# A mixture-of-experts transformer layer: each token through its two experts only, by way of DRAM, instead of through all eight

## The chip, the cores and the metric

The kernel runs on one core of one Trainium2 chip. A core has five engines that run side by side: TensorE (PE in the profile, with its weight loads listed apart as PEld), VectorE (DVE), ScalarE (ACT), GpSimd (POOL) and SyncE (SP, which here only issues transfers). They meet at semaphores, and each engine executes its own instructions in the order in which they are written. The metric is the time of one execution in microseconds (us); lower is better.

## The reference

The input is 4 batches of 512 tokens with 128 channels. One layer is an attention and a feed-forward part (FFN), each with a LayerNorm before it, one after it, and a residual:

```
x = x + layernorm(attn(layernorm(x)))
x = x + layernorm(ffn(layernorm(x)))

attn: q, k, v = x @ Wqkv, 16 heads of 8 channels
      q, k = rms_norm(q) * q_scale, rms_norm(k) * k_scale
      softmax(q k^T / sqrt(8)) @ v, heads joined, @ Wproj + bproj
ffn:  y = rmsnorm(x) * rms_w
      logits = y @ gate_w.T; vals, idx = top_k(logits, 2); w = softmax(vals)
      h = silu(y @ W1[e]) * (y @ W2[e])         # e of 8 experts, 352 hidden
      x + sum over the two chosen e of w_e * (h @ W3[e])
```

Only two of the eight experts have a weight other than zero for a token.

## The kernel before

A batch is 4 token tiles of 128. Attention works in 16 units per batch: unit u is group g = u // 4 of four heads and key tile m = u % 4. `scores` makes four matmuls (one per head, in four row groups of TensorE), `exps` takes the exponential on ScalarE from PSUM into `probs`, and `weighted` multiplies by v and a column of ones. Two score banks are in turn when an FFN runs beside the attention (`exps` then makes four instructions of 128x512, L774), four when it runs alone (two of 128x1024, L764).

The FFN works in 24 slots per batch, one for each expert and each third of its 352 hidden channels (128, 128 and 96 rows), always for all 512 tokens. A slot is: `expand` twice (up and gate), each three f16 matmuls of 512 columns, since values and weights are split into a high and a low f16 part (L633 to L635); `tanh` on ScalarE (L781); two multiplications on VectorE (`hidden`, L1135 and L1141); the high part of the product on VectorE or ScalarE (L1146, L791) and the low part on GpSimd (L452); `contract`, twelve f16 matmuls of 128 columns (L646), two slots later; and after every third slot `combine` adds the expert's result times its routing weight (L1159), which is zero for six experts of eight.

Batches are staggered: in one stage of 24 slots run the attention of batch b (units in slots 0 to 15), the FFN of batch b-1 and the preparation of batch b+1 (LayerNorm, qkv, norms of q and k by Newton steps on VectorE, transposes of q and k through TensorE). The stages in the middle are one hardware loop; the first (attention alone) and the last (FFN alone) are written out. What stands in which slot is fixed by tables of slot numbers, and every engine walks the same slots in order, so the order of the work is written by hand. The output of a batch goes to DRAM by one transfer (L399); no other transfer runs after the loads at the start.

## Time and profile before

| what | us |
|---|---|
| median of 3 runs | 445.25 (444.69 to 446.8) |
| span of the profiled execution, first to last instruction | 443.4 |
| PE busy | 373.8 (84%) |
| DVE busy | 346.3 (78%) |
| ACT busy | 282.7 (64%) |
| POOL busy | 153.1 (35%) |
| first exponential begins | 29.03 |
| attention of batch 0 alone | 29 to 84 |
| three stages with attention and FFN | 84 to 374 |
| FFN of batch 3 alone, and the end | 374 to 443 |

The profiled execution has no time beside its span on record; its span is 1.9 us under the median of the runs. Busy time is a share of the span: an engine can be busy and yet not what the others wait for, so the stages are read one by one. Matmul records overlap, since matmuls are pipelined: the distance between two starts is what one costs in a row, not its mean duration.

### The profile page before, as it was taken

To read this page: it belongs to the slowest core of one execution; us is meant where nothing else is said; L and a number is where in the kernel's file an instruction comes from. 1 tells how busy PE (TensorE), PEld (TensorE's weight loads), DVE (VectorE), ACT (ScalarE), POOL (GpSimd) and SP (SyncE) were. 2 spreads that over 40 slices of the span, in tenths; PEclk is the share of its full clock that TensorE was granted. 3 is DMA by queue.
4 is the path that set the end of the run, shared out by engine and by line. 5 is a ranking of instruction groups with operands and counts; after the bars stand their busy time and mean duration, and the time that the engine had idled before them with its cause. 6 is when DMAs were issued, how large, how long until landed. Compare 5 with 4: busy or idle time off the path is not lost. (4 is left out here: it accounts for less than half of the span.)

```text
span 443.4 us, 9012 instructions
## 1 busy us (share of the span) xinstructions
PE 373.8 (84%) x2968; PEld 185.4 (42%) x2968; DVE 346.3 (78%) x939; ACT 282.7 (64%) x456; POOL 153.1 (35%) x156
## 2 busy tenths in 40 slices
PE   7178886699999997758999998699999997968981
PEld 6042213434443454413443455333444454535650
DVE  3969974669489799859679889889556589898874
ACT  2269896487777657644777775768777645434550
POOL 3126002132333346222333235533333255544551
PEclk9779999899999999997999999989999999999995
DMA  8800000000000000000000000000000000000000
GB/s 266 267 1 0 1 1 0 1 1 1 2 1 2 2 2 0 1 26 1 0 0 1 0 0 1 0 8 18 1 0 2 2 1 0 2 0 25 3 1 24
DMA packets 8391, 7.42 MB, mean 17 GB/s; under 512 B 416, under 2 KB 8096, under 8 KB 8096
## 3 DMA queue, kind: packets, MB, share of 16 engines
q1 hardware_dynamic: 8352, 6.95, 5.1%
q8 instruction: 18, 0.29, 0.2%
q14 instruction: 21, 0.17, 0.1%
HBM read 5.90 MB, written 1.05 MB: 16 GB/s over the span
## 5 line engine op out<-in xcount | busy, mean ns | idle before, releaser
L452 POOL TENSOR_TENSOR hid_lo<-hid,hid_hi 128x512 f16<-128x512 f32 (+1 forms) x96 | 116.0, 1209 | 194.6 <-DVE hid_hi L1146 125.9
L774 ACT ACTIVATE probs<-bank,shift 128x512 f32<-128x512 f32 x192 | 121.5, 684 | 48.0 <-PE bank L606 47.1
L1135 DVE SCALAR_TENSOR_TENSOR act<-th,bank 128x512 f32<-128x512 f32 (+1 forms) x96 | 65.4, 681 | 46.3 <-ACT th L781 44.5
L633 PE MATMUL bank<-yT,w_hi 128*128 128x512 f16 (+3 forms) x192 | 75.5, 393 | 17.9 <-DVE hid L1141 15.0
L781 ACT ACTIVATE th<-bank 128x512 f32<-128x512 f32 (+1 forms) x96 | 57.0, 594 | 37.6 <-PE bank L635 37.2
L646 PE MATMUL bank<-w_hi,hid_hi 128*128 128x128 f16 (+1 forms) x384 | 70.2, 221 | 10.1 <-POOL hid_lo L452 8.4
L635 PE MATMUL bank<-yT,w_lo 128*128 128x512 f16 (+3 forms) x192 | 74.0, 386 | 0.0
L634 PE MATMUL bank<-yT,w_hi 128*128 128x512 f16 (+3 forms) x192 | 74.0, 386 | 0.0
L618 PE MATMUL bank<-probs,v_ext 128*32 128x512 f32 x512 | 69.0, 611 | 1.0 <-ACT probs L764 0.6
L646 PE MATMUL bank<-w_hi,hid_lo 128*128 128x128 f16 (+1 forms) x384 | 69.7, 220 | 0.0
L646 PE MATMUL bank<-w_lo,hid_hi 128*128 128x128 f16 (+1 forms) x384 | 69.7, 220 | 0.0
L1141 DVE TENSOR_TENSOR hid<-act,bank 128x512 f32<-128x512 f32 (+1 forms) x96 | 65.8, 685 | 3.3
L646 PEld LDWEIGHTS bank<-w_hi,hid_hi 128*128 128x128 f16 (+1 forms) x384 | 37.5, 98 | 59.2 <-issue 26.6
L606 PE MATMUL bank<-qkT 32*128 32x512 f16 x256 | 52.3, 390 | 5.1 <-ACT probs L764 4.5
L633 PEld LDWEIGHTS bank<-yT,w_hi 128*128 128x128 f16 (+1 forms) x192 | 20.3, 106 | 48.5 <-DVE hid L1141 25.6
L646 PEld LDWEIGHTS bank<-w_lo,hid_hi 128*128 128x128 f16 (+1 forms) x384 | 37.7, 98 | 2.9
L646 PEld LDWEIGHTS bank<-w_hi,hid_lo 128*128 128x128 f16 (+1 forms) x384 | 37.7, 98 | 0.0
L791 ACT ACTIVATE hid_hi<-hid 128x512 f16<-128x512 f32 (+1 forms) x48 | 29.9, 623 | 9.1 <-DVE hid L1141 8.8
L606 PEld LDWEIGHTS bank<-qkT 32*128 32x128 f16 x256 | 13.4, 91 | 50.5 <-issue 16.8
L764 ACT ACTIVATE probs<-bank,shift 128x1024 f32<-128x1024 f32 x32 | 33.5, 1123 | 1.5 <-PE bank L606 1.4
L635 PEld LDWEIGHTS bank<-yT,w_lo 128*128 128x128 f16 (+1 forms) x192 | 20.6, 108 | 21.8 <-issue 1.3
L1159 DVE SCALAR_TENSOR_TENSOR acc<-bank,route,acc 128x128 f32<-128x128 f32 x84 | 23.6, 343 | 2.8 <-PE bank L646 2.8
(141 smaller groups left out, 445.5 us busy)
## 6 DMA issues: line engine op xcount, KB each, us to landing
w_raw<-in_w1T SPq DMA_DIRECT2D x1, 1408.0 KB, 7.1
w_raw<-in_w2T SPq DMA_DIRECT2D x1, 1408.0 KB, 10.2
w_raw<-in_w3T SPq DMA_DIRECT2D x2, 512.0 KB, 12.2
out_dram<-result SPq DMA_DIRECT2D x4, 256.0 KB, 2.3
stream<-in_x SPq DMA_DIRECT2D x1, 768.0 KB, 5.7
w_raw<-in_w3T SPq DMA_DIRECT2D x1, 384.0 KB, 9.7
stream<-in_x SPq DMA_DIRECT2D x1, 256.0 KB, 2.6
wqkv_sb<-in_wqkv SPq DMA_DIRECT2D x1, 192.0 KB, 2.9
```

The lines of the kernel that those rows point to most:

```text
L452: pool.tensor_tensor(hid_lo[0:rows, k % HR, :], hid[0:rows, k % HR, :], hid_hi[0:rows, k % HR, :], ALU.subtract).then_inc(s_lo, 1)
L606: pe.matmul(banks[n % len(banks)][:, :], qkT[r, G + g, m * P:(m + 1) * P], qkT[r, g, :], start=True, stop=True).then_inc(s_qk, 1)
L618: ins = pe.matmul(o_bank[32 * j:32 * j + 32, :], v_ext[:, m * H + 4 * g + j, :], probs[:, (4 * u + j) % PR, :], start=m == 0, stop=m == T - 1,
L633: pe.matmul(dst[0:rows, :], hi, y_b[:, 0:N], start=True, stop=False)
L634: pe.matmul(dst[0:rows, :], hi, y_b[:, N:2 * N], start=False, stop=False)
L635: pe.matmul(dst[0:rows, :], lo, y_b[:, 0:N], start=False, stop=True).then_inc(done, 1)
L646: ins = pe.matmul(banks[e % len(banks)][:, t * C:(t + 1) * C], h[0:rows, k % HR, t * P:(t + 1) * P], w[0:rows, e, i, :], start=i == 0 and ...
L764: act.activation(probs[:, n % PR:n % PR + 2, :], groups[2 * pair][:, :, :], ACT.Exp, bias=shift[:, :]).then_inc(s_exp, 2)
L774: act.activation(probs[:, n % PR, :], banks[n % len(banks)][:, :], ACT.Exp, bias=shift[:, :]).then_inc(s_exp, 1)
L781: act.activation(th[0:rows, k % 2, :], up_banks[k % 2][0:rows, :], ACT.Tanh, scale=0.5).then_inc(s_tanh, 1)
L1135: v.scalar_tensor_tensor(out=act2[0:rows, k % 2, :], in0=th[0:rows, k % 2, :], scalar=1.0, in1=up_banks[k % 2][0:rows, :], op0=ALU.add, op ...
L1141: v.tensor_tensor(hid[0:rows, k % HR, :], act2[0:rows, k % 2, :], banks[k % len(banks)][0:rows, :], ALU.mult).then_inc(s_hid, 1)
```

## The change

The attention, the FFN and the transfers are all written anew on one time axis without a loop. There are 16 slots per stage, one for each unit, and `SLOTS` = 115 in all. Batch b has its attention in slots 16b to 16b+15, its post-processing (projection, LayerNorms, router) in the next 16, and its FFN tiles in slots 16b+30 to 16b+44 (`LAG` = 14). The tiles of a batch now are 15 groups of 128 rows; a row is one token for one of its two experts, and all rows of a tile belong to one expert.

- VectorE works out for every token and choice a row number (`choose`, `rows_of`), by counting with small matmuls (`rank`), and for every tile its expert (`tile_e`).
- GpSimd scatters the rows of y, high and low f16 parts together, into a DRAM tensor by eight indirect transfers of 128 rows (`send`, slot 11). SyncE reads them back transposed in three transfers (`rows_in`, slot 13).
- TensorE loads a tile's expert number into a register (`value_load`) and addresses the weights by it. A tile takes 18 f16 matmuls of 128 columns (`expand`) and three f32 ones (`contract`).
- The results are copied to SBUF on VectorE (`evacuate`), stored to DRAM in four transfers (`rows_out`) and gathered again by eight indirect transfers (`fetch`, slot 14). VectorE adds the two rows of each token with their weights (`combine`).
- Up and gate have one PSUM bank each instead of two and one, and the contraction writes into the last quarter of the gate bank. Tanh and the products have 128x384 elements.
- The four score banks are one buffer: a unit's four heads are one exponential of 128x2048, and the next unit's scores wait for it.
- qkv is made from centred tokens and not from normalised ones; 1/std goes to v and to the epsilon of the q and k norms. The last LayerNorm's centring is put into W3 (`centre_w3`).
- From batch 1 on, q and k are transposed by SyncE's transfers (`stack_in`), not through TensorE.

TensorE around one FFN slot of the loop before: the end of a contraction, then up and gate of a slot.

```order
L646 MATMUL bank<-w_hi,hid_lo 128x128
L633 MATMUL bank<-yT,w_hi 128x512 [waits act_done]
L634 MATMUL bank<-yT,w_hi 128x512
L635 MATMUL bank<-yT,w_lo 128x512
L631 REGISTER_ALU
L633 MATMUL bank<-yT,w_hi 128x512 [waits hid_done]
L634 MATMUL bank<-yT,w_hi 128x512
L635 MATMUL bank<-yT,w_lo 128x512
L646 MATMUL bank<-w_hi,hid_hi 128x128 [waits hid_low]
```

TensorE in one FFN tile of the change (`room` holds the transposed rows of y, `w_sb` is W3): the contraction of the tile before, then the register load, then the beginning of up.

```order
L581 ISA [waits hid_done]
L581 MATMUL up_gate<-w_sb,hid 128x128
L581 ISA
L581 MATMUL up_gate<-w_sb,hid 128x128
L581 ISA
L581 MATMUL up_gate<-w_sb,hid 128x128
L624 TENSOR_LOAD tile_e
L624 ISA x2
L572 ISA [waits act_done]
L572 MATMUL up_gate<-room,w_hi 128x128 x2
L572 REGISTER_ALU
L572 MATMUL up_gate<-room,w_lo 128x128
```

Before, a contraction waits for a product two slots old, and up and gate of a new slot stand ahead of it. Now the contraction of tile i-1, which waits for that tile's product, stands ahead of the load and of up and gate of tile i, and register instructions stand between the matmuls.

GpSimd in the loop before: the low parts of the products, one for each slot, and the power for the last LayerNorm.

```order
L336 REGISTER_ALU
L452 TENSOR_TENSOR hid_lo<-hid,hid_hi 128x512 [waits hid_high_act]
L336 REGISTER_ALU
L452 TENSOR_TENSOR hid_lo<-hid,hid_hi 96x512 [waits hid_high_act]
L431 TENSOR_TENSOR f_rstd<-f_var,neg_half 128x4 [waits final_var]
```

GpSimd late in the third stage of the change: the scatter of batch 1 and behind it the gather of batch 0 (`room` takes the fetched rows here), then the same power.

```order
L409 DMA y_rows<-y_split,row_no 1920x256 [waits ysT1_in,ysT0_in,ysT2_in,y_ready,rows_ready]
L409 DMA y_rows<-y_split,row_no 1920x256 x7
L421 DMA room<-o_rows,row_no 128x128 [waits weights_split,o_rows_stored]
L421 DMA room<-o_rows,row_no 128x128 x7
L370 TENSOR_TENSOR f_rstd<-f_var,neg_half 128x4 [waits final_var]
```

The queue of GpSimd holds no product of the FFN any more, and sixteen indirect transfers a batch instead; the gather stands behind the next batch's scatter.

SyncE in the same stage of the change (before, it issued nothing in a stage but the one store of a finished batch):

```order
L319 DMA o_rows<-o_tiles 128x4x128 [waits evacuated]
L312 DMA_TRANSPOSE room<-y_rows 128x2x640 [waits rows_sent]
L312 DMA_TRANSPOSE room<-y_rows 128x2x640 x2
L319 DMA o_rows<-o_tiles 128x3x128 [waits evacuated]
L319 DMA o_rows<-o_tiles 128x4x128 [waits fetched,evacuated]
```

The last store of one batch's results stands behind the transposing reads of the next batch, which wait for its scatter to land.

The diff, cut to its core (functions of the same name are replaced whole):

```diff
-TILES = E * len(PARTS)
-SLOTS = TILES
+TILES = K * N // P + E - 1
+ROWS = TILES * P
+LAG = 14
+SLOTS = UNITS * (B + 1) + LAG + TILES + 6
+def tile_at(g):
+    b, i = divmod(g - UNITS - LAG, UNITS)
+    return (b, i) if 0 <= b < B and i < TILES else None
...
+            def rows_in(b):
+                sp.wait_ge(s_sent, 16 * K * T * (b + 1))
...
+                for c in range(CHUNKS):
+                    r = slice(c * CHUNK_TILES * P, (c + 1) * CHUNK_TILES * P)
+                    sp.dma_start_transpose(ysT[:, b % 2, :, r], y_rows[r, :]).then_inc(s_ysT[c], 16)
+            def rows_out(b, j):
+                sp.wait_ge(s_evac, TILES * b + min(4 * j + 4, TILES))
...
+            def send(b):
...
+                for t in range(T):
+                    for k in range(K):
+                        pool.indirect_dma_start(
+                            y_rows, bass.IndirectOffsetOnAxis(row_no[:, b % 2, t, k:k + 1], 0),
+                            y_split[:, t, :, :].rearrange("p s c -> p (s c)"), None).then_inc(s_sent, 16)
+            def fetch(b):
+                pool.wait_ge(s_stored, 16 * STORES * (b + 1))
...
+            def scores(b, u):
+                if b * UNITS + u > 0:
+                    pe.wait_ge(s_exp, b * UNITS + u)
...
+            def expand(b, i, which, e):
+                n = b * TILES + i
+                if n > 0:
+                    pe.wait_ge((s_act, s_evac)[which], n)
+                for c, (first_row, rows) in enumerate(PARTS):
+                    at = bass.ds(e * DE + first_row, rows)
+                    dst = ug_ps[0:rows, which, c * P:(c + 1) * P]
+                    for s, (w, y) in enumerate(((w_hi, 0), (w_hi, 1), (w_lo, 0))):
+                        ins = pe.matmul(dst, w[:, which, at], ysT[:, b % 2, y, i * P:(i + 1) * P],
+                                        start=c == 0 and s == 0, stop=s == 2, skip_group_check=True)
+            def contract(b, i, e):
+                pe.wait_ge(s_hid, n + 1)
+                for c, (first_row, rows) in enumerate(PARTS):
+                    w3 = w3_sb[0:rows, bass.ds(e, 1), c, :].rearrange("p a c -> p (a c)")
+                    ins = pe.matmul(ug_ps[:, 1, W:W + C], hid[0:rows, n % HR, c * P:(c + 1) * P], w3,
...
+            for g in range(SLOTS):
+                p, s, att, post, prep = stage(g)
+                if att is not None:
+                    scores(att, s)
+                for name, b in uses_at(g, False):
+                    misc_use(name, b)
+                if 0 < g <= B * UNITS:
+                    weighted(*divmod(g - 1, UNITS))
+                now, then = tile_at(g), tile_at(g - 1)
+                if then is not None:
+                    contract(*then, expert.pop(then))
+                if now is not None:
...
+                    expert[now] = pe.value_load(tile_e[0:1, b % 2, i:i + 1], min_val=0, max_val=E - 1)
+                    expand(b, i, 0, expert[now])
+                    expand(b, i, 1, expert[now])
...
+            def exps(b, u):
+                act.activation(probs[:, u % 2, :, :], scores_ps[:, :, :], ACT.Exp,
+                               bias=shift[:, :]).then_inc(s_exp, 1)
...
+                if done is not None:
+                    evacuate(*done)
+                if now is not None:
+                    hidden_act(*now)
...
+                if now is not None:
+                    hidden(*now)
```

## Rows read from the trace of the kernel before

**Rows 1.** The page, part 1: busy time, share and instructions of each engine.

```profile
PE 373.8 (84%) x2968; PEld 185.4 (42%) x2968; DVE 346.3 (78%) x939; ACT 282.7 (64%) x456; POOL 153.1 (35%) x156
```

**Rows 2.** Windows by stage: from:to, length, busy (instructions), clock, DMA share, GB/s.

```profile
37.00:84.00 47.00, 35.55 (x264) 14.77 (x264) 36.01 (x90) 36.82 (x45) 7.38 (x11) 1.00 0.00 1
84.00:180.00 96.00, 89.79 (x696) 41.73 (x694) 77.78 (x208) 69.61 (x118) 34.21 (x33) 0.98 0.01 2
277.00:374.00 97.00, 88.64 (x717) 42.21 (x715) 72.73 (x208) 66.83 (x117) 36.80 (x33) 0.98 0.01 4
374.00:434.00 60.00, 51.81 (x483) 32.05 (x482) 51.94 (x135) 28.83 (x51) 30.08 (x27) 1.00 0.02 6
```

**Rows 3.** The chain that ended last, FFN alone: start, us, what.

```profile
407.98 0.67 PE bank L646 x12
...
409.95 0.67 PE bank L646 x12
```

**Rows 4.** Groups of instructions: tanh, the two products, the copy of qkv.

```profile
L781 ACT ACTIVATE th<-bank 128x512 f32<-128x512 f32 (+1 forms) x96 | 57.0, 594 | 37.6 <-PE bank L635 37.2
L1135 DVE SCALAR_TENSOR_TENSOR act<-th,bank 128x512 f32<-128x512 f32 (+1 forms) x96 | 65.4, 681 | 46.3 <-ACT th L781 44.5
L1141 DVE TENSOR_TENSOR hid<-act,bank 128x512 f32<-128x512 f32 (+1 forms) x96 | 65.8, 685 | 3.3
...
L722 ACT ACTIVATE qkv<-bank 128x384 f32<-128x384 f32 x16 | 7.9, 495 | 7.6 <-PE bank L546 7.5
```

**Rows 5.** Timeline, attention: start, us, engine, line, op, count [idle before].

```profile
29.03 10.16 ACT L764 ACTIVATE probs<-bank,shift 128x1024 f32<-128x1024 f32 x10 [0.94 <-PE bank L606]
...
33.53 1.06 PE L618 MATMUL bank<-probs,v_ext 128*32 128x512 f32 x8
...
49.63 0.40 PE L606 MATMUL bank<-qkT 32*128 32x512 f16 x4
...
191.37 1.27 ACT L774 ACTIVATE probs<-bank,shift 128x512 f32<-128x512 f32 x2 [0.29 <-PE bank L606]
```

**Rows 6.** TensorE's sequencer, one line: duration ns min/median/max.

```profile
L643 PEldq EVENT_SEMAPHORE  x16: 51/51/51, 296.4 to 427.5; - x16
L643 PEldq ALU_OP  x14: 32/32/32, 107.0 to 283.0; - x14
```

**Rows 7.** ScalarE's table load, from the groups.

```profile
L716 ACT ACT_TABLE_LOAD x1 | 1.3, 1283 | 0.7 <-PEq L1294 0.7
```

**Rows 8.** Timeline: an issue, a preparation's ends, f32 matmuls, a power and its user.

```profile
2.25 0.43 SPq L383 DMA_DIRECT2D ks_sb<-in_k_scale  x1
...
14.45 0.23 DVE L962 TENSOR_SCALAR msq<-ssq 128x128 f32<-128x128 f32 x1
...
23.01 1.23 DVE L1018 TENSOR_TENSOR stack<-kw,stack 128x1024 f16<-128x1024 f32 x1
...
73.21 1.05 PE L578 MATMUL bank<-wproj_c,attnT 128*128 128x128 f32 x8
...
75.95 1.01 POOL L431 TENSOR_TENSOR p_rstd<-p_var,neg_half 128x4 f32<-128x4 f32 x1 [5.47 <-DVE p_var L912]
77.00 1.12 DVE L1050 SCALAR_TENSOR_TENSOR stream<-bank,p_rstd,stream 128x128 f32<-128x128 f32 x4 [1.13 <-POOL p_rstd L431]
```

**Rows 9.** Transfers: KB each, median us from issue to landing.

```profile
w_raw<-in_w1T SPq DMA_DIRECT2D x1, 1408.0 KB, 7.1
...
out_dram<-result SPq DMA_DIRECT2D x4, 256.0 KB, 2.3
```

**Rows 10.** Windows of 4 us, columns as in rows 2.

```profile
176.00:180.00 4.00, 2.47 (x28) 1.61 (x26) 3.88 (x11) 2.94 (x7) 2.04 (x2) 1.00 0.00 0
...
196.00:200.00 4.00, 0.00 (x0) 0.00 (x0) 0.96 (x8) 0.00 (x0) 0.00 (x0) 0.75 0.02 6
200.00:204.00 4.00, 2.71 (x9) 0.59 (x13) 3.81 (x15) 0.68 (x2) 0.78 (x1) 0.50 0.01 2
```

1465 lines of the change are left out of this document (707 added, 758 removed).

## The prediction

> **What bounds the kernel now.** I read the windows by stage first, then the chain of waits, then the timeline of one slot in each kind of stage. The page's busy shares alone name TensorE, with 84% [rows 1]. By stage [rows 2] that holds where attention and FFN run together: TensorE is busy 89.8 of 96 us, VectorE 78, ScalarE 70. With the attention alone nobody is above 80% (ScalarE 36.8 of 47). With the FFN alone the chain consists of TensorE, at 1.97 us from one contraction to the next (409.95 - 407.98, [rows 3]). The reader is to see there that 12 matmuls of 128 columns take 0.67 us, 0.056 each, so that six of 512 columns take the other 1.30, 0.216 each. A batch's FFN is 24 x 1.97 = 47 us of TensorE, and the three stages of 96 us carry it together with the attention. So the change cuts what bounds 290 of 443 us. The question is what the waits in its place cost.
>
> **What it removes and adds on TensorE.** Columns first. Before, a batch's FFN has 24 x (6 x 512 + 12 x 128). Now it has 15 tiles of 18 x 128 f16 columns, 18 x 0.056 = 1.0 us, and three f32 matmuls of 128 columns. Eight f32 records take 1.05 us with a last one of 0.27 [rows 8], 0.11 apart, and there are two records to a matmul: 0.66 us. That is 15 x 1.66 = 25 us, 22 less per batch. To it come register instructions, 6 + 6 for up and gate and 3 in the contraction, at 0.03 to 0.05 us [rows 6], partly behind queued matmuls: I take 0.2 for up and gate together and 0.1 for the contraction. And one load of a register from SBUF per tile, which no row shows. From below it costs as much as a register instruction, 0.05; from above ScalarE's table load, 1.28 [rows 7], since that too fetches before the engine can go on. The middle is 0.65, and I take that for want of a nearer row; it starts when the contraction's matmuls are handed over, so 0.4 of it is seen.
>
> The Trainium skill ("DMA: Bandwidth & Descriptors", section on latency and other measured facts) gives about 600 ns as the floor of a tensor load. No row here shows it; with 0.6 for 0.65 the sum below would be 3 us less, over 60 tiles.
>
> **FFN alone, per tile.** Before, the work was pipelined two slots deep and TensorE alone paced it. Now a tile is one chain, since the next tile's up stands behind the contraction that waits for this tile's product: up 0.6 (half of 1.0 + 0.2), until it is visible 0.2, tanh of 384 columns 0.5 (the copy of 384 is 0.495, [rows 4]), two products of 384 columns at 0.55 each (0.68 for 512 with a start of about 0.15), three hops of 0.03, the contraction 0.76, the load 0.4: 3.65 us. Gate (0.6) and the evacuation hide beside tanh and the products. A batch of 15 tiles is 55 us where 47 stood: TensorE's gain is eaten by the chain. Slots 64 to 92 hold 28 tiles: 102 us. In slots 64 to 79 VectorE's post-processing of batch 3 stands between the products. It has up to 3 or 4 us in a slot where 1.8 hide (the router, the LayerNorm of x, the combination), 15 us over with the transport below.
>
> **Attention alone, slots 0 to 29.** Exponentials: two of 512 take 1.27, ten of 1024 take 10.16 [rows 5], so 512 columns more cost 0.38 and one of 2048 takes 1.02 + 0.76 = 1.78 us, against 2.54 for four. But the four banks are one buffer: scores 0.4 and two hops of 0.11 do not overlap with it. A unit takes 2.4 us, where two pairs of banks gave 2.03. 16 units are 38, and copies on ScalarE of 0.6 that do not fit the 0.6 us between exponentials, and VectorE's splitting of the weights, add 6: 44. In slots 16 to 29 VectorE has a batch's post-processing and a preparation, about 38 us, so 3.0 a slot: 42. The first exponential I leave at 29: a wait for GpSimd's power (1.0, [rows 8]) goes, more loads compete at the start. The projection and the transposes between 70 and 84 us, now exposed, become hidden; that is the gain of this part: 86 us hold 30 slots, of which 16 are batch 0's.
>
> **Both together, slots 30 to 63.** TensorE per slot: scores 0.32, weighted 1.0 (1.06 with its tail, [rows 5]), transposes and qkv on average 0.65, contraction 0.76, load 0.4, up and gate 1.2: 4.35, I take 4.4, so 34 x 4.4 = 150. The chain of 3.65 fits beside it, but VectorE's preparation now stands between a tile's two products, from 14.45 to 24.24 us in the trace [rows 8] and 3.4 for the squares, 13 us in six slots, of which 0.8 a slot hides: +9 once. The post-processing adds 9 over two stages, the transport 6, two slots without a tile give 3 back: 171.
>
> **The way through DRAM.** For a tile to begin in slot 14, the scatter begins in slot 11. Eight indirect transfers are issued one after another by GpSimd. No row shows one. From below an issue is 0.43 [rows 8], from above a landing of 2.3 each [rows 9]. The nearest row is GpSimd's smallest operation, 1.01 [rows 8], and I take 1.1: 9 us, landing 2, the first transposing read 3 (a plain landing 2.3, from above 7.1, what 1408 KB take, [rows 9]). That is 14 us against three slots: 9 of attention alone, so 6 stall at slot 30 with TensorE's queue standing; 13 later, where 1 to 3 stall. The gather too is 9 + 2 behind a store of 2.3, with two slots for it. After the last tile nothing hides it: contraction, copy and store 4, gather 11, combination and moments 4, power 1, last addition 1.3, store 2.3: 23 us, where before the last combination to the end took some 12.
>
> **Sum.** 29 + 44 + 42 + 6 + 171 + 102 + 15 + 23 = 432 for the span, 443.4 before. The median of the runs was 1.9 above its span, so **434 us** against 445.25, 2.5% less. A gain of 22 x 4 us of TensorE work leaves 11.
>
> **Rivals.**
> *Loads and registers are nearly free.* The register instructions take 32 to 51 ns and matmuls are queued; nothing in the trace shows them delaying a matmul. Against it: a load must return before an address is known. Without the 0.4 and the 0.1 to 0.2: 60 tiles x 0.45 less, 407 us.
> *The load is dear (slower than before).* Each tile's load stands on the chain, with nothing queued behind it that could run. At 1.28 and not overlapped it adds 0.88 x 60 = 53: 487. From 0.2 above my value, so from a load of 0.85 us, the kernel is slower than before.
> *The transport is late.* If an indirect transfer takes 2.3 rather than 1.1, a leg of eight is 10 us longer, with five exposures (four first tiles and the last gather), less a slack of some 10: 474. From 1.4 on it is no gain. SyncE's order makes it worse, as the last store waits for the next scatter. For it: nothing in this trace has such transfers; against it: the queues are empty otherwise.
> *TensorE's clock falls.* With the FFN alone TensorE would work 2.3 of 3.65 us. The trace has the clock at 1.00 with 2.47 of 4 us busy, and at 0.50 (1.2 GHz instead of 2.4) after 4 us of nothing [rows 10]. If it stays at the lower level in the 28 tiles, up and contraction take 1.26 longer on the chain: 469. The Trainium skill ("TensorE: Matmul & The Clock Gate") says that the default is throttled and activity releases it; by that rule this case is open, and by the rows it is unlikely, but for the 6 us stall.
>
> **Chances.** Forecast 0.48, with its own range of 415 to 452 (the load from 0.4 to 0.9, transfers from 0.9 to 1.3): faster 0.33, same 0.05, slower 0.10. Free loads 0.22, all faster. Dear loads 0.12, late transport 0.12, lower clock 0.06, all slower. Within 0.5% (2.2 us) is no change that a measurement of this kernel can tell. So faster 0.55, same 0.05, slower 0.40. The range is 396 to 484: below, free loads and quick transfers together; above, nearly the dear load.
>
> **What would show it.** In the timeline of the FFN alone: 3.65 us between two contractions, and TensorE idle in front of up, for the load, by 0.4 us. Among the waits: TensorE's up for the transposing read at the first tile of each batch, longest (6) at the first. One exponential per unit of 1.8 us, 2.4 apart early on. On GpSimd indirect transfers of 1.1 each. VectorE's busy time falls from 346 to about 250 while the waits grow. Wrong it would be if the slots with attention take over 5 us, or if the FFN alone takes under 3 or over 4.5.

## The result and the profile after

The changed kernel takes 465.25 us (median of 4 runs, 463.44 to 466.28), the kernel before took 446.02 us in the same comparison: a ratio on record of 1.0418, 95% interval 1.0374 to 1.0462 (the two medians alone would give 1.043). It is 4.2% slower, where 434 us and 2.5% faster were forecast. The profiled execution has a span of 461.7 us.

The page of the changed kernel, its busy shares and the slices (columns as in [rows 1]):

```profile
span 461.7 us, 7731 instructions
...
PE 309.7 (67%) x2528; PEld 189.2 (41%) x2528; DVE 231.8 (50%) x725; ACT 189.0 (41%) x194; POOL 130.4 (28%) x152
...
PE   4516925777587887799919999946797763766500
...
PEclk9556886999789999879969999986767755798955
```

TensorE fell from 84% [rows 1] to 67% and VectorE's busy time from 346 us to 232, yet the span grew. Over the whole run no engine bounds the kernel any more: it waits. A slice is 11.5 us. The low digits of its TensorE row are the 1 in the third slice (23 to 35 us, before the first exponential), the 2 in the sixth (58 to 69), the 1 in the 21st (231 to 242), the 4 in the 27th (300 to 312) and the 3 in the 34th (381 to 392), and in or just behind each of them the granted clock goes down. The windows of the changed kernel in the stages of [rows 2] put numbers to that (busy us of each engine, granted clock, DMA share, GB/s):

```profile
39.00:95.00 56.00, 35.07 (x220) 9.23 (x216) 35.23 (x62) 38.97 (x33) 10.78 (x14) 0.85 0.13 19
...
146.00:228.00 82.00, 71.16 (x647) 43.42 (x646) 46.79 (x144) 47.42 (x47) 20.92 (x23) 0.94 0.24 45
...
305.00:391.00 86.00, 54.67 (x425) 46.64 (x424) 41.60 (x152) 9.66 (x20) 28.44 (x30) 0.68 0.18 43
```

Only the second of these, attention and FFN together, has TensorE near its limit (71 of 82). Slots 0 to 15 (first line) keep no engine above 70%.

The stretches of the forecast's sum against the measured ones, read from the starts of the exponentials and tanhs (first exponential 39.3, slot 16 at 95.5, slot 30 at 141.0, slot 64 at 302.4 by TensorE's first matmul in it, end of the last tanh, slot 92, at 434.9):

| stretch | forecast | measured | difference |
|---|---|---|---|
| up to the first exponential | 29 | 39.3 | +10.3 |
| slots 0 to 15 | 44 | 56.2 | +12.2 |
| slots 16 to 29 | 42 | 45.5 | +3.5 |
| slots 30 to 63, stall at 30 included | 177 | 161.4 | -15.6 |
| slots 64 to 92 | 117 | 132.5 | +15.5 |
| tail | 23 | 26.8 | +3.8 |
| sum | 432 | 461.7 | +29.7 |

**The start.** VectorE's first operation and what ScalarE does before it can work, from timelines of the changed kernel (start, us, engine, line, operation, idle before and its releaser):

```profile
12.07 0.87 DVE L785 BATCH_NORM_STATS2 stats<-stream 128x6 f32<-128x128 f32 x4 [12.07 <-DMA stream<-in_x]
...
1.72 9.45 ACTq L635 DMA_DIRECT2D w_sb<-in_w3T  x3
11.20 1.28 ACT L638 ACT_TABLE_LOAD   x1 [11.20 <-issue]
```

x is there at 12.07 us; in the trace of before VectorE begins at 3.43. SyncE issued the loads of the FFN weights then, behind its others; ScalarE now issues these 4.2 MB from 0.8 us on, beside SyncE's x. The first 256 KB of x take 11.2 us to land and not 2.6, and ScalarE itself is held by its own issues until 11.2. The Trainium skill ("DMA: Bandwidth & Descriptors", section on issuing engines that are not separate queues) says that transfers started by different engines run on the same DMA engines and interleave; the trace agrees, 11.2 for 2.6 us.

**The hole in slot 6.** ScalarE's timeline:

```profile
58.99 1.97 ACT L674 ACTIVATE probs<-scores,shift 128x2048 f32<-128x2048 f32 x1 [0.50 <-PE scores L547]
68.72 1.15 ACT L665 ACTIVATE stack<-qn 128x512 f16<-128x512 f32 x2 [7.76 <-DVE qn L858]
...
71.20 1.95 ACT L674 ACTIVATE probs<-scores,shift 128x2048 f32<-128x2048 f32 x1
```

The pitch of the exponentials is 2.47 us and then once 12.2. In batch 0 VectorE's preparation of batch 1 begins in slot 5 (`first_slot`) and makes `qn` in slot 9, but ScalarE has its copies of `qn` in slot 6 of every stage, and waits for it with the exponentials of slots 7 to 9 behind it.

**The gather.** GpSimd's first and last of the eight gathering transfers at slot 48, then VectorE's timeline there:

```profile
225.14 0.98 POOL L421 DMA_INDIRECT room<-o_rows,row_no  x1 [9.61 <-DMA o_rows<-o_tiles]
...
233.93 0.94 POOL L421 DMA_INDIRECT room<-o_rows,row_no  x1 [0.30 <-issue]
```

```profile
228.58 0.56 DVE L1015 TENSOR_TENSOR hid<-act,up_gate 128x384 f32<-128x384 f32 x1
236.45 1.14 DVE L1031 SCALAR_TENSOR_TENSOR room<-room,w_top,xin 128x128 f32<-128x128 f32 x4 [7.32 <-DMA room<-o_rows,row_no]
...
240.49 0.54 DVE L1006 SCALAR_TENSOR_TENSOR act<-th,up_gate 128x384 f32<-128x384 f32 x1
```

An indirect transfer takes 0.96 us and 0.30 until the next: 1.26. Eight of them last 10 us and the last lands 2.5 us after its start, so the combination of batch 0 can begin at 236.45. What stands ahead of the first, SyncE's timeline and VectorE's last evacuation of the batch:

```profile
216.81 5.31 SPq L312 DMA_TRANSPOSE room<-y_rows  x3
222.16 0.58 SPq L319 DMA_DIRECT2D o_rows<-o_tiles  x1
```

```profile
221.11 0.29 DVE L1024 COPY o_tiles<-up_gate 128x128 f32<-128x128 f32 x1 [1.24 <-PE up_gate L581]
```

The last store of the rows stands behind the three transposing reads of the next batch, but that costs little: the rows are complete at 221.40 and the store goes out at 222.16, 0.8 us later (0.0 in the two batches behind it, 295.60 and 295.63, 369.13 and 369.16). From the complete rows to the last gathered one it is 15.1 us (221.40 to 236.45): 0.8 until the store, 3.0 until the gather starts, 8.8 until its last transfer starts, 2.5 until that has landed. VectorE is at the combination after 7.7 us (229.14).

The combination is the first thing in VectorE's slot 48, so from 229.1 to 240.5 no product is made: 7.3 us of waiting and 4 of the combination itself. The wait list of VectorE for the whole run shows that this is not once:

```profile
DVE room L1031 <- DMA room<-o_rows,row_no: 35.3, 4, 13.7
```

The fourth wait, 13.7, is at the end of the program; the other three make 21.6. Slots 48, 64 and 80 each last 12.9 to 13.9 us instead of 3.7, some 10 too long.

**The FFN-alone tile.** The chain of waits through two tiles (start, us, what):

```profile
404.22 0.56 DVE act L1006
...
404.81 0.56 DVE hid L1015
...
405.50 0.93 PE up_gate L581 x6
406.43 0.17 issue
406.61 0.85 PE up_gate L572 x9
...
407.48 0.50 ACT th L689
```

From act to act it is 3.78 us (404.22 to 408.00); the forecast's chain had 3.65. TensorE, which ran at 1.97 us a slot and waited for nobody [rows 3], now has 1.8 of 3.8 on this chain (contraction and up), and none of it overlaps with what the other engines do for this tile.

### The profile page after: what moved, and what is told of

Read it like the earlier page. It is cut to its first block, busy times and chain, and to the rows that moved or that the text cites. A ratio compares the mean times of both kernels' runs of the same rounds, so it can differ in the third digit from the quotient of the medians.

```text
span 461.7 us, 7731 instructions
## 1 busy us (share of the span) xinstructions
PE 309.7 (67%) x2528; PEld 189.2 (41%) x2528; DVE 231.8 (50%) x725; ACT 189.0 (41%) x194; POOL 130.4 (28%) x152
## 4 chain that ended last, share of the span: by engine, by line
PE 24%; DVE 14%; issue 13%; POOL 12%; DMA 6%; ACT 3%; SPq 1%; POOLq 0%; DVEq 0%; ACTq 0%
PE up_gate L572 10%; PE up_gate L581 8%; POOL room L421 6%; DVE hid L1015 3%; POOL y_rows L409 3%; DVE act L1006 3%; ACT th L689 2%; PE o_acc L559 2%; DMA o_rows<-o_tiles 2%; DMA room<-o_rows,row_no 2%; SPq L312 1%; PE misc L479 1%; PE scores L547 1%; DMA y_rows<-y_split,row_no 1%; DMA room<-y_rows 1%
## 5 line engine op out<-in xcount | busy, mean ns | idle before, releaser
L674 ACT ACTIVATE probs<-scores,shift 128x2048 f32<-128x2048 f32 x64 | 125.9, 1967 | 62.2 <-PE scores L547 61.6
L572 PE MATMUL up_gate<-room,w_hi 128*128 128x128 f16 x720 | 96.4, 246 | 39.2 <-DVE o_tiles L1024 34.0
L572 PEld LDWEIGHTS up_gate<-room,w_hi 128*128 x720 | 60.5, 119 | 60.1 <-issue 48.9
L581 PE MATMUL up_gate<-w_sb,hid 128*128 x360 | 64.0, 321 | 31.1 <-DVE hid L1015 30.9
L572 PE MATMUL up_gate<-room,w_lo 128*128 128x128 f16 x360 | 84.7, 241 | 0.0
L581 PEld LDWEIGHTS up_gate<-w_sb,hid 128*128 128x128 f32 x360 | 51.5, 215 | 64.5 <-issue 64.5
L559 PE MATMUL o_acc<-probs,v_ext 128*32 128x512 f32 x512 | 73.5, 648 | 0.4 <-ACT oT L682 0.4
L1006 DVE SCALAR_TENSOR_TENSOR act<-th,up_gate 128x384 f32<-128x384 f32 x60 | 33.2, 553 | 58.9 <-ACT th L689 58.9
L572 PEld LDWEIGHTS up_gate<-room,w_lo 128*128 x360 | 43.0, 119 | 0.5
L1015 DVE TENSOR_TENSOR hid<-act,up_gate 128x384 f32<-128x384 f32 x60 | 33.2, 553 | 8.4 <-DVE act L1006 4.9
```

What stands on the lines that cost most here:

```text
L559: ins = pe.matmul(o_ps[32 * j:32 * j + 32, 0, :], v_ext[:, b % 2, m * H + 4 * g + j, :], probs[:, u % 2, j, :], start=m == 0, stop=m == T - 1,
L572: ins = pe.matmul(dst, w[:, which, at], ysT[:, b % 2, y, i * P:(i + 1) * P], start=c == 0 and s == 0, stop=s == 2, skip_group_check=True)
L581: ins = pe.matmul(ug_ps[:, 1, W:W + C], hid[0:rows, n % HR, c * P:(c + 1) * P], w3, start=c == 0, stop=c == len(PARTS) - 1, skip_group_che ...
L674: act.activation(probs[:, u % 2, :, :], scores_ps[:, :, :], ACT.Exp, bias=shift[:, :]).then_inc(s_exp, 1)
L1006: v.scalar_tensor_tensor(out=act2[:, n % 2, :], in0=th[:, n % 2, :], scalar=1.0, in1=ug_ps[:, 0, 0:W], op0=ALU.add, op1=ALU.mult).then_inc ...
L1015: v.tensor_tensor(hid[:, n % HR, :], act2[:, n % 2, :], ug_ps[:, 1, 0:W], ALU.mult).then_inc(s_hid, 1)
```

## The experiments

Each ratio is against the kernel before on the same chip, which took 447.1 to 448.3 us there. A difference from the changed kernel (1.0418) is taken between ratios, times 448; with intervals of 0.2 to 0.7 points on either side and 0.4 for the changed kernel, under 3 us is no difference, and for runs 5, 8 and 10 to 13 under 4.

**1. The weight loads.** ScalarE's five loads move behind SyncE's others:

```diff
             sp.dma_start(gw[:, :], gate_wT).then_inc(s_attn_w, 16)
+            sp.dma_start(w_raw[:, 0, :], w1T).then_inc(s_ffn_w, 16)
+            sp.dma_start(w_raw[:, 1, :], w2T).then_inc(s_ffn_w, 16)
...
-            act.dma_start(w_raw[:, 0, :], w1T).then_inc(s_ffn_w, 16)
...
```

> The three FFN weight loads go back to the end of SyncE's loads, as in the kernel before, instead of being issued by ScalarE at 0.8 us. Theory (the loads of 4.2 MB delay x from 2.6 to 11.2 us and ScalarE's table load to 11.2): the first exponential moves from 39.3 to about 30, the whole is 8 to 10 us shorter, 456 instead of 465. Rival (the later start is made up for, since VectorE's splitting of the weights and TensorE's clock set the pace of batch 0): the first exponential is earlier but the exponential of slot 16 stays at 95 to 96, and the time at 463 to 466.

459.35 us, ratio 1.0251 (1.0228 to 1.0275): 7.5 less. x is there at 3.85 us, the first exponential at 31.6, that of slot 16 at 88.7 where it was 95.5. The rival falls. Of the 10.3 us over the forecast 2.6 remain at the first exponential, and VectorE's and GpSimd's timelines of this run show a loss of that size:

```profile
3.85 0.87 DVE L785 BATCH_NORM_STATS2 stats<-stream 128x6 f32<-128x128 f32 x4 [3.85 <-DMA stream<-in_x]
...
5.17 1.52 DVE L797 TENSOR_SCALAR var_eps<-moments 128x4 f32<-128x4 f32 x1
5.25 3.58 DVE L1057 TENSOR_SCALAR xc<-stream,moments 128x128 f32<-128x128 f32 x4
```

```profile
3.16 3.50 POOL L367 MEMSET v_ext<- 128x4096 f32 x1
...
6.95 1.74 POOL L370 MEMSET o_tiles<- 128x1920 f32 x1
```

An operation on 4 columns takes 1.52 us where the changed kernel has 0.17, and is over when GpSimd's fill of `v_ext` is. The four behind it, which centre the tokens (`xc`), take 3.58 us where the changed kernel has 0.86, and are over at 8.83, 0.1 us behind the fill of `o_tiles`; TensorE's first transposes wait for them. In the changed kernel x came after these fills. The Trainium skill ("SBUF — State Buffer", section on who interferes with whom) says that a tensor_scalar of VectorE in a two-port mode and an operation of GpSimd keep each other out for the whole instruction; these rows agree in their times, but whether the operations ran in such a mode no row shows. No run has the fills elsewhere, so the share of this in the 2.6 us is not shown.

**2. The high parts.**

```diff
-                if s == 6 and prep is not None:
+                if s == (10 if p == 0 else 6) and prep is not None:
                     high_parts(prep)
```

> In batch 0 ScalarE copies the high parts of batch 1 in slot 10, after VectorE has made qn in slot 9, instead of in slot 6; nothing else is moved. Theory (ScalarE's in-order wait is the 12 us hole between the exponentials of slots 6 and 7): the pitch there falls from 12.2 to under 3.5 us, the exponential of slot 16 comes at 84 to 87 instead of 95.5, the time is 9 to 12 us less, 455. Rival (VectorE's preparation of batch 1 is the limit, the hole only moves to slot 10 or 11, or to slot 16, which waits for the transposes): under 3 us less.

459.64 us, 1.0235 (1.0207 to 1.0262): 8 less. The exponentials of slots 6 and 7 are 2.5 us apart, slot 16 comes at 89.1 (95.5). Of the 10 us of the hole, 6.4 remain won at slot 16; the rest went into slots 9 to 12, whose pitches are now 2.5 to 4.3, where VectorE's preparation and ScalarE's copies for it stand. The expectation of 9 to 12 us, with slot 16 at 84 to 87, was a little too high, and its theory held.

**3. The combination later.**

```diff
-                if s == 0 and 0 <= p - 3 < B:
+                if s == 4 and 0 <= p - 3 < B:
                     combine(p - 3)
...
-                if s == 2 and 0 <= p - 3 < B:
+                if s == 7 and 0 <= p - 3 < B:
                     finish(p - 3)
```

> The combination of a batch's fetched rows is moved from the top of slot 0 of a stage to slot 4, its power to slot 5, its last addition to slot 7 and the store to slot 8. Theory (the gather's 11 us stand in VectorE's queue at slots 48, 64 and 80 and stop everything): the three holes of 12 to 14 us go, each to under 2; 25 to 32 us less, 435. If the clock of TensorE falls only because of the holes, the FFN-alone tiles between slots 65 and 78 also go from 4.4 to 3.8 us and the gain is 32 to 38. Rival (the hole only moves: scatter, reads and gathers share one queue order, and the next stage waits for them somewhere else, such as TensorE for the transposing reads): under 10 us less.

The power, the last addition and the store behind it move along. 447.19 us, 0.9971 (0.9952 to 0.9991): 20 less, by itself all that the change had lost, and 5 short of the 25 to 32 expected. VectorE's wait for the gathered rows is down to the one at the end (13.8). The three holes went, and a part came back in another shape, in the chain at slot 52:

```profile
246.85 1.15 DVE room L1031 x4
...
248.02 1.15 DVE acc L1031 x4
...
253.42 0.29 DVE o_tiles L1024
```

Here the combination (4 us) and the LayerNorm of x stand in one slot in front of the evacuation and of act: 6.6 us (246.85 to 253.42).

**4. Constant expert numbers.**

```diff
-                    expert[now] = pe.value_load(tile_e[0:1, b % 2, i:i + 1], min_val=0, max_val=E - 1)
+                    expert[now] = i % E
```

> The expert number of each tile is a constant (tile number modulo 8) and not loaded into a register, so up, gate and the contraction have fixed addresses; this leaves out the look-up of the expert, and the FFN uses other experts' weights. Theory (the load is 0.3 + 0.15 us and partly hidden): 0.3 to 0.4 us less per FFN-alone tile, 3.4 instead of 3.75 to 3.8, and 10 to 20 us less over 60 tiles. Rival (dynamic addressing is what made the change slower: besides the load each of 39 matmul operands pays): over 0.8 us less per tile, 40 us or more, 425.

The kernel leaves the look-up out, so its FFN uses other experts' weights and its result is another. 445.96 us, 0.9936 (0.9914 to 0.9957): 21.6 less, 0.36 for each of 60 tiles. The FFN-alone tile is 3.2 us (401.56 to 404.76 between two tanhs), 0.58 less than 3.78. So the load with all register instructions costs 0.58 where nothing hides it. The forecast's 0.5 to 0.6 for both was right, neither free nor dear; the theory here, 0.3 to 0.4 a tile and 10 to 20 in all, was a little low. TensorE's sequencer, in the changed kernel, has the load itself (duration in ns, min/median/max):

```profile
L624 PEldq TENSOR_LOAD <-tile_e x60: 295/302/488, 144.0 to 432.6; - x60
```

The Trainium skill ("DMA: Bandwidth & Descriptors", section on latency) gives about 600 ns as the floor of such a load. Its record here lasts 302 ns in the median; the measurement decides.

**5. The load ahead of the contraction.**

```diff
+                if now is not None:
...
+                    expert[now] = pe.value_load(tile_e[0:1, b % 2, i:i + 1], min_val=0, max_val=E - 1)
                 if then is not None:
                     contract(*then, expert.pop(then))
...
-                    expert[now] = pe.value_load(tile_e[0:1, b % 2, i:i + 1], min_val=0, max_val=E - 1)
```

> TensorE loads the expert number of the next tile before the contraction of the last one, while it waits for hid, instead of behind it; nothing else. Theory (constant expert numbers gave 20 us less because the load of 0.30 + 0.15 us stood on the chain of each tile): nearly all of this comes back, FFN-alone tile 3.3 instead of 3.75, 15 to 20 us less, 448. Rival (it is the dynamic addressing of the matmuls that costs, register instructions per operand): FFN-alone tile stays at 3.6 or more, under 7 us less.

452.8 us, 1.0134 (1.0062 to 1.0207): 12.7 less where 15 to 20 were expected, FFN-alone tile 3.28 as expected. In the slots with FFN alone nearly all of the load's price comes back by issuing it while TensorE waits for hid; the dynamic addresses themselves are nearly free (3.28 against 3.2).

**6. More work for TensorE.**

```diff
                     expand(b, i, 1, expert[now])
+                    if g >= B * UNITS + 1:
+                        for _ in range(8):
+                            pe.transpose(scores_ps[:, 0, 0:P], ident[:, :], ident[:, :])
```

> In the 28 FFN-alone slots TensorE does eight more f32 transposes of the identity (128 columns, about 0.9 us at full clock) into an idle PSUM bank behind gate, in time in which it waits for hid; all else is the same. Theory (the granted clock of 0.5 to 0.6 between 336 and 384 us comes from little work on TensorE, and costs 0.6 us per tile): the clock there goes to 0.9 or more, tiles fall from 4.4 to 3.8, and in all 5 to 10 us less. Rival (the pace there comes from VectorE's post-processing; the clock does not matter): no change within 2 us, or 5 to 10 us more if the transposes reach into the contraction's start.

465.35 us, 1.0377 (1.0325 to 1.0429): within what can be told. Windows of the FFN-alone slots, first of the changed kernel, then of this one:

```profile
330.00:378.00 48.00, 37.47 (x289) 32.23 (x288) 23.00 (x82) 6.61 (x14) 19.26 (x21) 0.68 0.23 54
```

```profile
333.00:381.00 48.00, 39.43 (x378) 33.35 (x377) 23.68 (x86) 6.60 (x14) 18.75 (x20) 0.96 0.26 52
```

The clock rises from 0.68 to 0.96, and slots 65 to 80 last 59.6 us here and 59.4 there (from tanh to tanh). But the clock is not without effect. Two tiles of the changed kernel, from tanh to tanh, at either level:

```profile
374.35:378.80 4.45, 3.53 (x24) 3.04 (x22) 1.11 (x2) 0.49 (x1) 3.50 (x4) 0.50 0.23 63
411.21:414.95 3.74, 2.49 (x27) 1.93 (x25) 1.40 (x3) 0.49 (x1) 0.00 (x0) 1.00 0.24 70
```

A tile at the lower level takes 4.45 us and not 3.78, 0.67 more, and the changed kernel has some seven of its 28 there. The pitches of slots 65 to 91, without the three at which a hole or the first tile of the last batch stands, add up to 98.2 us in the changed kernel and 94.1 here: the lower clock cost 4 us. This run gives 3 of them back at slot 78, where the first tile of the last batch comes 6.9 us after the one before and not 3.8, since TensorE waits 3.0 for the transposing reads; why they were late was not looked into.

**7. Preparation and post-processing behind the products.** VectorE's order in a slot:

```diff
+                if s == 6 and post is not None:
+                    post_y(post)
+                if done is not None:
+                    evacuate(*done)
+                if now is not None:
+                    hidden_act(*now)
+                if now is not None:
+                    hidden(*now)
                 if post is not None:
...
-                if done is not None:
-                    evacuate(*done)
-                if now is not None:
-                    hidden_act(*now)
                 if prep is not None:
...
-                if now is not None:
-                    hidden(*now)
```

> VectorE makes a tile's two products (act, hid) and the evacuation first in each slot; the preparation of the next batch and the post-processing, which stood before or between them, come behind them (except yn in slot 6, for which ScalarE waits). Theory (in slots 30 to 63 the chain up, tanh, act, hid, contraction sets the pace, and 3.0 us of VectorE's preparation stands inside it in six slots of each of two stages, up to 3 us of post-processing in others): the 34 slots fall from 161 to about 140 us, the time is 15 to 25 less, 445. Rival (TensorE's 4.35 us of work per slot sets the pace, and the post-processing, now later, holds the copies of ScalarE up): under 6 us less, possibly more than before.

480.67 us, 1.0715 (1.0684 to 1.0747): 13 more, and both theories fall. VectorE's and TensorE's timelines around slot 41:

```profile
198.81 0.19 DVE L950 TENSOR_TENSOR mask<-hot 128x32 f16<-128x32 f32 x1
199.15 0.18 PE L523 MATMUL misc<-mask,before 128*128 128x32 f16 x1 [2.67 <-DVE mask L950]
...
205.52 0.19 DVE L965 SCALAR_TENSOR_TENSOR place<-first,misc 128x32 f32<-128x32 f32 x1
...
205.76 0.66 PE L479 MATMUL misc<-ident,oT 128*128 128x128 f32 x4 [1.86 <-DVE place L965]
```

The mask is made behind hid of slot 40, and TensorE's `rank` waits for it at the head of slot 41 with that tile's contraction behind it; the next transposes wait for `place` in the same manner. Slots 40 to 42 together last 18.6 us instead of 14.6.

**8. Only the preparation behind the second product.**

```diff
                 if now is not None:
                     hidden_act(*now)
+                if now is not None:
+                    hidden(*now)
                 if prep is not None:
...
-                if now is not None:
-                    hidden(*now)
```

> Only VectorE's preparation of the next batch moves from between a tile's two products to behind the second; the post-processing and the routing stay where they are. Moving both had cost 14 us. Theory (in a one-deep chain VectorE's work hides only between hid and the next act, where 2 us of TensorE and ScalarE stand, and nothing hides between act and hid; the loss came from the routing, whose mask TensorE's rank waits for at the head of the next slot): 3 to 8 us less than the changed kernel. Rival (work behind hid stands before the evacuation and the next act all the same): within 2 us of it.

458.18 us, 1.0241 (1.0189 to 1.0293): 7.9 less. So the reason holds for work that nobody waits for in the next slot, and what run 7 lost came with the post-processing. Its two waits above are the part that the rows show, 4.6, 4.6 and 3.1 us in its three stages; the rest of it is not split further.

**9. Four edits together.** Those of runs 1 and 2, the combination in slot 2 behind the products, and SyncE's store before the reads:

```diff
-                if s == 13 and post is not None:
-                    rows_in(post)
                 done = tile_at(g - 1)
                 if done is not None and (done[1] % 4 == 3 or done[1] == TILES - 1):
                     rows_out(done[0], done[1] // 4)
+                if s == 13 and post is not None:
+                    rows_in(post)
```

> Four edits together: weight loads behind SyncE's others; high parts in slot 10 of batch 0; the combination in slot 2 of its stage behind the two products (power in slot 3, last addition in slot 5, store in slot 6); SyncE stores the last rows before it issues the transposing reads. Theory (the four waits are in series, so their prices add): 8 + 8 + 25 to 30 = 41 to 46 us less than the changed kernel, 420. The moved combination alone had given 20, since in slot 4 it stood with the first addition in front of the products for 7 us; in slot 2 behind them it should give 27 or more. Rival (the prices overlap, or the gather is not in by slot 2 when SyncE's store comes late): 430 or more.

444.56 us, 0.9925 (0.9898 to 0.9951): 22 less, where the prices of runs 1 to 3 make 36. SyncE's order, which had not been run by itself, is where the rest goes (SyncE's timeline, TensorE's, and TensorE's wait list):

```profile
206.84 0.36 SPq L324 DMA_DIRECT2D o_rows<-o_tiles  x1
...
207.24 5.09 SPq L317 DMA_TRANSPOSE room<-y_rows  x3
...
212.55 0.28 PE L577 MATMUL up_gate<-room,w_hi 128*128 128x128 f16 x2 [4.30 <-DMA room<-y_rows]
```

```profile
PE up_gate L577 <- DMA room<-y_rows: 14.8, 3, 5.6
```

The store has to wait for the last evacuation, and the reads, now behind it, come late for the first tile of the next batch: from the last tanh of a batch to the first of the next it is 9.8, 10.7 and 9.5 us instead of 5.6, 5.6 and 3.9, some 15 in all. The gain could only have been the 0.8 us by which the store had been late.

**10. Up before the contraction.**

```diff
-                if then is not None:
-                    contract(*then, expert.pop(then))
...
                     expand(b, i, 0, expert[now])
+                    if then is not None:
+                        contract(*then, expert.pop(then))
                     expand(b, i, 1, expert[now])
```

> TensorE issues up of a tile (and the load of its expert number) before the contraction of the tile before, instead of behind it; nothing else is moved. Theory (the FFN-alone tile of 3.75 us is one chain: up, tanh, act, hid, contraction and load): the cycle becomes act 0.55, hid 0.55, contraction 0.93 and 0.2 until seen, evacuation 0.3 = 2.6 us, the load hides behind the wait for act; 2.6 to 2.8 per tile, 25 to 30 us less over 28 tiles, and some 10 to 15 less in slots 30 to 63, so 425. Rival (TensorE's own work or VectorE's post-processing sets the pace outside the last 13 tiles): last tiles 2.7, but under 15 us less in all.

476.64 us, 1.0623 (1.0554 to 1.0692): 9 more; the theory falls. Timeline of an FFN-alone tile:

```profile
413.39 0.55 DVE L1017 TENSOR_TENSOR hid<-act,up_gate 128x384 f32<-128x384 f32 x1 [0.91 <-DVE act L1008]
...
414.51 1.59 PE L581 MATMUL up_gate<-w_sb,hid 128*128 x6
416.15 0.29 DVE L1026 COPY o_tiles<-up_gate 128x128 f32<-128x128 f32 x1 [2.20 <-PE up_gate L581]
...
416.58 0.39 PE L572 MATMUL up_gate<-room,w_hi 128*128 128x128 f16 x2 [0.47 <-DVE o_tiles L1026]
```

The contraction writes into the gate bank. So gate waits for the evacuation, the evacuation for the contraction, that now for up, and hid for gate: a cycle of 4.42 us. It has TensorE's gate, up and contraction in it, so it hangs on the clock, which is 0.57 in that stretch. Tiles of this run from tanh to tanh, at either level:

```profile
410.34:414.76 4.42, 3.66 (x25) 3.16 (x25) 1.31 (x3) 0.49 (x2) 0.00 (x0) 0.50 0.02 6
436.49:440.30 3.81, 2.53 (x25) 1.94 (x26) 1.30 (x3) 0.49 (x2) 0.00 (x0) 0.99 0.23 69
```

At the upper level the tile takes 3.8 us, as in the changed kernel (only this one and the one before it are near that level here): the shared bank is enough to spoil the 2.6 to 2.8 expected, and the lower clock makes the loss, 0.6 us a tile in most of these slots.

**11. and 12. Five edits together, without and with two exponentials to a unit.** Runs 1, 2, 5, 10 and the combination in slot 2.

> Five edits together: weight loads behind SyncE's others (gave 7), high parts in slot 10 (8), the combination behind the products in slot 2 of its stage, the load of the expert number ahead (13) and up before the contraction. SyncE's order stays as it was: with the store before the transposing reads the first tile of a batch had waited 9.8 and 10.7 us instead of 5.6. Theory (the prices add, and SyncE's order had eaten about 13 of the four edits' gain): 7 + 8 + 25 + 30 to 40 less than the changed kernel, 385 to 400. Rival (with shorter tiles the transport of 13 us has less time to hide, and the holes return at slots 48, 64 and 80): 410 or more.

> As the kernel with the five edits, but the scores of a unit are two pairs of banks, each with its own exponential of 1024 columns and its own semaphores. Theory (one exponential of 2048 over one buffer leaves ScalarE idle for scores 0.4 and two hops in each unit: 2.5 instead of 2.05): in slots 0 to 29 up to 0.45 us less a unit, where nothing else is in the way, 5 to 10 us less in all. Rival (an exponential of 2048 saves the fixed part of an instruction, 0.25 us, and copies and GpSimd set the pace): within 2 us, or slower.

432.4 us, 0.964 (0.9577 to 0.9703), and 432.43, 0.9643 (0.9582 to 0.9704). Both beat the kernel before, but carry the cycle of run 10: tiles of 3.5 to 3.6 us where the clock is 1.00 and 4.4 where it is 0.50. That is over the 385 to 400 expected. The pairs bring nothing in all. ScalarE's timeline of run 11 shows a part of why:

```profile
44.19 1.97 ACT L680 ACTIVATE probs<-scores,shift 128x2048 f32<-128x2048 f32 x1
...
46.06 0.48 ACT L648 ACTIVATE qkv<-misc 128x384 f32<-128x384 f32 x1
...
46.66 1.97 ACT L680 ACTIVATE probs<-scores,shift 128x2048 f32<-128x2048 f32 x1
```

An exponential of 1.97 and a copy of 0.48 fill the 2.47 us; the scores are made beside the copy. In units without a copy the pairs do take 2.1 us, and the tanh of slot 30 starts 2.9 us earlier than in run 11 (128.36 for 131.27), but that of slot 92 at 401.7 in both; where it is lost again was not looked into.

**13. The edits that each gained, together.** Runs 1, 2, 5, 8, and the combination in slot 2 behind the products.

> The edits that each gained by themselves, together: weight loads behind SyncE's others (7.5), high parts in slot 10 (8), the combination behind the products in slot 2 of its stage (20 to 25), the load of the expert number ahead of the contraction (13), VectorE's preparation behind the second product (8). Up stands behind the contraction as in the changed kernel. Theory (the prices add, the move of up is what held the earlier combination of edits at 432): 57 to 62 us less than the changed kernel's 467, so 405 to 412, FFN-alone tile 3.3. Rival (shorter slots let the transport of 13 us come out again at slots 46, 48, 62 and 64): 418 or more.

406.1 us, 0.9104 (0.9045 to 0.9162): 59 less than the changed kernel. The single prices, 7.5 + 8 + 20 + 12.7 + 7.9 = 56, add. The kernel is also run 9 with runs 5 and 8 and without SyncE's new order; 22 + 12.7 + 7.9 are 43, so that order had cost some 16 us, as the waits of run 9 say. The 34 slots of attention and FFN now take 143 us (161.4), and TensorE is the bound there again, busy 124.6 of the first 137 us, as the window shows:

```profile
124.00:261.00 137.00, 124.61 (x1212) 76.33 (x1208) 83.25 (x276) 86.18 (x84) 42.94 (x45) 0.98 0.25 54
```

**14. A bank of its own for the output.** As 13; in the FFN-alone slots the contraction writes to the idle score banks, gate waits for hid, and up goes first.

```diff
+        def o_dst(n):
+            return scores_ps[:, n % 2, 0:C] if alone(n) else ug_ps[:, 1, W:W + C]
...
-                    pe.wait_ge((s_act, s_evac)[which], n)
+                    if which and alone(n - 1):
+                        pe.wait_ge(s_hid, n)
+                    else:
+                        pe.wait_ge((s_act, s_evac)[which], n)
```

> As the kernel with those five edits; in the FFN-alone slots the contraction writes to one of two PSUM banks that the scores no longer use, gate therefore waits for hid and not for the evacuation, and up stands ahead of the contraction of the tile before. Theory (in the run with up ahead the cycle was hid, up, contraction, evacuation, gate, hid through the shared bank): the cycle is now hid, contraction 0.93, gate 0.6 and two waits of 0.2, hid 0.55: 2.4 to 2.7 us a tile, clock over 0.9, 28 tiles x 0.7 = 15 to 22 us less than five_edits. Rival (TensorE's clock falls with up ahead for another reason, and its work of 2.4 us at full clock takes 4 at half): tiles of 3.3 or more, no gain.

393.78 us, 0.8803 (0.8757 to 0.8849): 12 to 13 less than run 13 and 12% less than the kernel before. Tiles last 2.7 to 2.8 us (tanhs at 353.2, 356.0, 358.7, 361.5). The gain is below the 15 to 22 expected. Slots 64 to 79 keep VectorE's post-processing, only some 16 of the 28 tiles are at 3.0 us or less, and the shorter slots let the transport out again: TensorE's first matmul of slot 78 waits 3.8 us for the transposing reads. Up ahead of the contraction gains when the output has a bank of its own, so the shared bank is what took the gain from that order: at clock 1.00 a tile takes 3.5 to 3.6 us with it (run 11) and 2.7 to 2.8 without (here). The clock is 0.86 from 320 to 364 us with up in the same place, and a tile at 0.50 takes 3.45 us here (341.2 to 344.6).

## Why the prediction was wrong

Its direction was wrong, its forecast 31 us too low; 465 lies inside the range of 396 to 484. By its own steps:

- **The first exponential "I leave at 29"** with "more loads compete at the start". This step failed: the competition was named and priced at nothing. It cost 10.3 us (run 1 gave 7.5 back). The prediction had the loads' sizes at hand in [rows 9]: 1408 KB take 7.1 us, and two of them and W3 are issued beside x.
- **Slots 0 to 15 at 44.** The terms were fair: an exponential is 1.97 (1.78 worked out), a unit 2.47 (2.4). The step that failed is that no wait between two engines' slot tables was priced, ScalarE's copy in slot 6 of what VectorE makes in slot 9. It is in the text of the kernel, not in the trace of before. Run 2 shows the place; 10 of the 12.2 us are this hole.
- **Slots 16 to 29** at 3.0 a slot: 3.25 measured.
- **The stall of 6 us at slot 30** (14 less 9 is 5 by its own figures): TensorE is idle 1.8 us in front of the first tile, in the timeline below. The scatter had begun at 128.42, 12.6 us before slot 30 and not 9, since GpSimd ran ahead of the exponentials. The profile names no releaser for this wait, but the first of the transposing reads went out at 139.81, and they land after 3.8 us at the least. Over-sized by 4.

```profile
144.97 0.28 PE L572 MATMUL up_gate<-room,w_hi 128*128 128x128 f16 x2 [1.79 <-issue]
```

- **34 slots at 4.4, in all 177** with prep, post, transport and stall. 161.4 measured, with a gather hole of 10 in it, so 151 without: over-sized by 26. TensorE's own work was right: 4.4 less 0.4 for the load and 0.3 for registers is 3.7, and it is busy 3.84 us a slot in run 13. The mean of the slots is 4.45 with everything in it. What failed here is the addition: "prep 9", "post 9", "transport 6" and "stall 6" were put on top of 4.4, though most of them lie beside slots whose TensorE work is under the mean; that is read from the slots and was not tested by itself. Without preparation, routing and qkv a slot takes 3.6 us (slots 42 and 43, with exponentials at 208.3, 211.9 and 215.5).
- **FFN alone** at 3.65: 3.78. Right, term by term: up until tanh 0.87 for 0.8, products 1.14 for 1.1, from the start of the contraction to that of up, load included, 1.11 for 1.16. Load and registers together were 0.58 by run 4 for 0.5 to 0.6.
- **Slots 64 to 92 at 117.** 28 tiles at 3.78 are 106, two gather holes of 10 make 126, and the lower clock 4 more, so nearly all of 132.5; the 15 us for post-processing and transport named the place and half of the price.
- **The gather "with two slots for it".** This is the step that cost most. Transfers were 1.26 for 1.1 and landing 2.2 to 2.5 for 2, so the sizes were fair. But its own figures, "9 + 2 behind a store of 2.3", are 13.3 us against two slots of 4.4, and neither those 4.5 us nor the combination's 4 at the head of VectorE's slot 0, with the products behind it, were priced three times over; a term of 6 stood for the whole transport. Measured it is 15.1 us against 7.7, and with the combination some 10 us at each of slots 48, 64 and 80, together 30. Run 3 gave 20 back, and run 13 shows that no hole is left. SyncE's order, which the prediction feared under the late transport, was worth 0.8 us once and nothing in the other two batches.
- **The tail** 26.8 for 23.

The misses of +10, +12 and +30 were partly made good by the over-sized 34 slots, so the net is 30. That 465 lies inside the range is owed to this and not to a right account.

The rivals. *Free loads* and *dear load* both fall by run 4 (0.58 us exposed with the registers, a load record of 0.30; the turning point was 0.85 for the load). *Late transport* had the right place and the wrong reason: its condition was a transfer of 1.4 or more, and it was 1.26; the loss came from what stood around the eight transfers. *TensorE's clock* did fall in the FFN-alone slots, to 0.68 over 48 us, and a tile at the lower level took 0.67 us more, where the rival had 1.26; but only some seven of 28 tiles were there, so the mechanism occurred and cost 4 us and not 35. What decided was none of them: loads issued beside x, and in-order queues that stand, ScalarE's for what VectorE makes three slots later, VectorE's three times for rows that are not back yet.

## What to carry to other kernels

When work on fixed slots is shifted for one batch or delayed by a transfer, go through every other engine's list for who reads the result in which slot, and put the reading instruction behind those that others wait for: one change of the order of loads and two of a slot number gave back 36 of 465 us, and no busy share showed them. A faster step that makes a chain one tile deep is worth its TensorE time only if loads of registers, evacuations and a shared PSUM bank are off that chain; here that was 13 us for the load and 12 for the bank. Prices of waits found singly added up to within 3 us, but one edit that had not been run by itself ate 14 of a combination's 36. And two tiles are compared at the same granted clock, or the order is blamed for what the clock did.

## What the runs showed of the hardware

- Loads of 4.2 MB issued by a second engine at the same time as one of 256 KB make the small one's landing 11.2 us instead of 3.0.
- While GpSimd filled 4096 columns in 3.50 us, an operation of VectorE on 4 columns took 1.52 us instead of 0.17 and ended with the fill; four of 128 columns behind it took 3.58 instead of 0.86 and ended with GpSimd's next fills (run 1).
- An indirect transfer of 128 rows occupies GpSimd 0.96 us, with 0.30 between two, whether it scatters 512 bytes a row or gathers them; the last lands 2.2 to 2.5 us after its start.
- The load of a register from SBUF has a record of 0.30 us. With the register instructions around it, it costs 0.58 us on a chain (3.78 against 3.2), and next to nothing when it is issued before a wait (3.28 against 3.2).
- The granted clock was 0.57 over 48 us of one tile after another in run 10, with TensorE's records busy for 38 of them, and 0.93 over 46 us of the same tiles in run 13, with 31 busy. What decides between the two was not found. A tile of the FFN alone took 4.45 us at 0.50 and 3.78 at 1.00 in the changed kernel, 4.4 and 3.8 in run 10, 3.45 and 2.7 to 2.8 in run 14.
